# Linear attention, softmax attention and experts on eight cores: a reordered opening, and the output projection as three fp32r products of high and low parts

### Which function is being tuned?

```python
def _linear_attention(x, Wq, Wk, Wv, Wo):
    Q = phi(x @ Wq); K = phi(x @ Wk); V = x @ Wv        # 16 heads of 64, phi = elu + 1
    num = causal sum over K V^T, times Q                 # cumsum of outer products
    den = maximum(Q . cumsum(K), 1e-6)
    return (num / den).reshape(b, t, 1024) @ Wo          # Wo: 1024 x 256
def _L0_attn_ref(x, ...):
    x = x + _linear_attention(_layernorm(x, ln1_g, ln1_b), Wq, Wk, Wv, Wo)
    return x + gelu(_layernorm(x, ln2_g, ln2_b) @ Wf1) @ Wf2
def reference(x, ...):                                   # x: 2 x 2048 x 256, float32
    x = _layernorm(x + _L0_attn_ref(x, ...))
    return _layernorm(x + _L0_ffn_ref(x, ...))           # softmax attention, then top-2 of 8 experts
```

### What was edited?

The output projection takes its two operands as fp32r high and low parts and sums three products (high by high, high by low, low by high). ScalarE's copy out of the bank `turn` writes the high part, and a new VectorE subtraction from the same bank (`lower_outputs`) writes the low part; only that frees the bank. Wo is split by GpSimd between Wv and Wf1. The buffers `oT` and part of `work` go away; the parts lie in `hidden_parts`. One half of a value projection is placed between scores and the turn of keys, and the order of small pieces at the step's end is changed. In the opening, Wk is loaded in two halves, ScalarE makes the high part of the first half, the two turns of the first rows use two banks, the first key projection waits for one chunk at a time, gain and shift are loaded from ScalarE's queue and the second half of the rows from SyncE's, and products of the identity with itself (`wake`) run ahead of and behind the first turns. `qw` is loaded late into `xn`, and `ow` and `b2` at the start of the softmax stage.

```diff
-        wo = sb("wo", [P, PAIRS, D])
-        qw, kw, vw = (sb(n, [P, DC, LAT]) for n in ("qw", "kw", "vw"))
+        wo = sb("wo", [P, 2, PAIRS, D], F32R)
+        kw, vw = (sb(n, [P, DC, LAT]) for n in ("kw", "vw"))
...
+        qw = xn[:, 0, :].rearrange("p (c n) -> p c n", c=DC)
...
-        work = sb("work", [P, 8, ST])
+        work = sb("work", [P, 6, ST])
...
-        oT = work[:, 6:8, :].rearrange("p f (h s) -> p (f h) s", s=P)
...
-        proj, rest = work[:, 4:7:2, :], work[:, 5:8:2, :]
-
-        feat2 = work[:, 6:8, :]
+        proj, rest = [work[:, 4, :], qT[:, 3, :]], [work[:, 5, :], qT[:, 4, :]]
+
+        feat2 = work[:, 0:2, :]
...
+        o_parts = hidden_parts[:, :, :, :].rearrange("p m f (h s) -> p m (f h) s", s=P)
...
+        def turned_bank(k, g, c):
+
+            return NUM[1] if k == 0 and g == 0 and c else TURNED[k][c]
...
-            sp.dma_start(x_norm[:, 0:NT // 2, :], xs[:, 0:NT // 2, :]).then_inc(x_first_ld[0], 16)
-            for i, name in enumerate(("L0_attn_Wk", "L0_attn_Wq")):
-                sp.dma_start(staged(i), by_chunk(a[name])).then_inc(in_ld[i], 16)
+            for i in range(2):
+                sp.dma_start(x_norm[:, 2 * i:2 * i + 2, :], xs[:, 2 * i:2 * i + 2, :]).then_inc(x_first_ld[i], 16)
+            for loaded, cols in ((in_ld[0], slice(0, 512)), (wk_rest_ld, slice(512, 1024))):
+                sp.dma_start(staged(0)[:, :, cols], by_chunk(a["L0_attn_Wk"])[:, :, cols]).then_inc(loaded, 16)
+            sp.dma_start(staged(1), by_chunk(a["L0_attn_Wq"])).then_inc(in_ld[1], 16)
             sp.wait_ge(small_ld, SMALL)
...
-            sp.dma_start(wo[:, :, :], by_chunk(a["L0_attn_Wo"])).then_inc(w_ld, 16)
...
+            sp.wait_ge(norm_turned[0], STEPS * DC)
+            for c in range(DC):
+                sp.dma_start(qw[:, c, :].rearrange("p (h d) -> p h d", h=H), q_cols[:, c, :, 0:KPH]).then_inc(qw_ld, 16)
...
-            for dst, name in ((ln1g, "L0_attn_ln1_g"), (ln1b, "L0_attn_ln1_b")):
-                pool.dma_start(dst[:, :], a[name].rearrange("(c p) -> p c", p=P),
-                               allow_slow_non_contiguous=True).then_inc(gain_ld, 16)
...
+                    if i == 0 and half == 0:
+                        pool.wait_ge(in_split[1], 4)
...
-                    for i, (w, name) in enumerate(((wv, "L0_attn_Wv"), (wf1, "L0_attn_Wf1"), (wf2, "L0_attn_Wf2"))):
+                    for i, w, name in ((0, wv, "L0_attn_Wv"), (3, wo, "L0_attn_Wo"), (1, wf1, "L0_attn_Wf1"), (2, wf2, "L0_attn_Wf2")):
                         split_late(i, w, name)
...
-                v.wait_ge(in_ld[i], 16)
-                for c in range(DC):
-                    v.tensor_copy(w[:, 0, c, cols], staged(i)[:, c, cols]).then_inc(in_split[i], 1)
+                if i or half:
+                    v.wait_ge(in_ld[1] if i else wk_rest_ld, 16)
+                    for c in range(DC):
+                        v.tensor_copy(w[:, 0, c, cols], staged(i)[:, c, cols]).then_inc(in_split[i], 1)
...
+            def lower_outputs(g, ch, half):
+
+                v.wait_ge(o_high, g * 8 + 2 * ch + half + 1)
+                v.tensor_tensor(hidden_parts[:, 1, half, :], TR[:, :], hidden_parts[:, 0, half, :], ALU.subtract).then_inc(o_taken, 1)
+
...
                 for ch in range(NT):
                     if ch:
                         update(g, ch - 1, 1, 3 * ch - 2)
+                        lower_outputs(g, ch - 1, 0)
                     mask(g, ch, 0)
                     mask(g, ch, 1)
+                    if ch:
+                        lower_outputs(g, ch - 1, 1)
 
...
                     if ch == NT - 1:
+                        lower_outputs(g, ch, 0)
...
+                lower_outputs(g, NT - 1, 1)
...
-            s.dma_start(x_norm[:, NT // 2:NT, :], xs[:, NT // 2:NT, :]).then_inc(x_first_ld[1], 16)
+            for dst, name in ((ln1g, "L0_attn_ln1_g"), (ln1b, "L0_attn_ln1_b")):
+                s.dma_start(dst[:, :], a[name].rearrange("(c p) -> p c", p=P),
+                            allow_slow_non_contiguous=True).then_inc(gain_ld, 16)
...
+            s.wait_ge(in_ld[0], 16)
+            for c in range(DC):
+                s.activation(wk[:, 0, c, 0:512], staged(0)[:, c, 0:512], ACT.Copy).then_inc(in_split[0], 1)
...
-                s.activation(oT[:, 4 * half:4 * half + 4, :].rearrange("p f s -> p (f s)"), TR[:, :],
-                             ACT.Copy).then_inc(o_taken, 1)
+                s.activation(hidden_parts[:, 0, half, :], TR[:, :], ACT.Copy).then_inc(o_high, 1)
...
-                if n == 0:
-                    pe.wait_ge(feat_split, g * DC + DC)
                 if n == 3 and g >= 2:
                     pe.wait_ge(v2_taken, g - 1)
                 if n >= 4:
                     pe.wait_ge(k_phi, g * PAIRS + n - 3)
-                pair_projection(wk, n, Z[n % 4], k_full)
+                pair_projection(wk, n, Z[n % 4], k_full, feat_split if n == 0 else None, g * DC)
...
+                    pe.wait_ge(late_split[3], 8)
                 pe.wait_ge(o_taken, g * 8 + 2 * ch + 2)
-                project(U[:, 0:D], lambda c: oT[:, c, :], lambda c: wo[:, c, :], u_full, PAIRS)
+                for f in range(PAIRS):
+                    for i, j in ((0, 0), (0, 1), (1, 0)):
+                        last = pe.matmul(U[:, 0:D], o_parts[:, i, f, :], wo[:, j, f, :],
+                                         start=(f == 0 and i == j), stop=(f == PAIRS - 1 and i == 1))
+                last.then_inc(u_full, 1)
...
                     scores(g, ch, 0)
+                    value_products(g, ch, 1, 0)
                     if ch and not ends:
                         turn_keys(g, ch, 0)
-                    values(g, ch, 1)
+                    value_products(g, ch, 1, 1)
...
+                turn_outputs(g, NT - 1, 0)
+                if first:
+                    state_update(g, NT - 1, 1, 3 * NT - 2)
+                elif not last:
+                    next_values(g - 1)
+                turn_outputs(g, NT - 1, 1)
                 if not first and not last:
-                    next_values(g - 1)
-                turn_outputs(g, NT - 1, 0)
-                if not last:
                     state_update(g, NT - 1, 1, 3 * NT - 2)
-                turn_outputs(g, NT - 1, 1)
                 if not first:
...
+            def wake(n):
+
+                for _ in range(n):
+                    pe.matmul(U[:, 0:P], ident[:, :], ident[:, :], start=True, stop=True)
+
             pe.wait_ge(made, 3)
-            for c in range(DC):
-                turn_norm(0, 0, c, xn)
+            wake(18)
+            pe.wait_ge(var_ready[0], 1)
+            wake(8)
+            turn_norm(0, 0, 0, xn)
+            turn_norm(0, 0, 1, xn)
+            wake(8)
...
+            pool.dma_start(ec.ow[:, :], a["L0_ffn_o_w"][0:LAT, :]).then_inc(ec.ld, 16)
+            pool.dma_start(ec.b2[:, :], a["L0_ffn_b2"]).then_inc(ec.ld, 16)
```

More of the change, by code:

```diff
@@ L35 @@
 EPS_DEN = 1e-6
[L38 to L43, removed]
 class Steps:
@@ L136, in linear_attention_stage @@
         vb = sb("vb", [P, LAT])
-        ident = sb("ident", [P, P])
+        ident = ec.ident
         causal = sb("causal", [P, P])
@@ L212, in linear_attention_stage @@
         made = sem("made")
+        wk_rest_ld = sem("wk_rest_ld")
         set_up = sem("set_up")
         late_ld = sem("late_ld")
-        late_split = [sem(f"{n}_split") for n in ("wv", "wf1", "wf2")]
+        late_split = [sem(f"{n}_split") for n in ("wv", "wf1", "wf2", "wo")]
+        o_high, qw_ld = sem("o_high"), sem("qw_ld")
         feat2_split, hidden_split, hidden_used = sem("feat2_split"), sem("hidden_split"), sem("hidden_used")
         var_ready, rstd_ready, norm_ready, norm_turned, norm_taken = (
-            [sem(f"{n}{k + 1}") for k in range(4)] for n in ("var_ready", "rstd_ready", "norm_ready", "norm_turned", "norm_taken"))
+            [sem(f"{n}{k + 1}") for k in range(3)] for n in ("var_ready", "rstd_ready", "norm_ready", "norm_turned", "norm_taken"))
         keys_turned, keys_taken = sem("keys_turned"), sem("keys_taken")
@@ L274, in _ @@
             q_cols = by_chunk(a["L0_ffn_q_w"]).rearrange("p c (h d) -> p c h d", h=H)
-            for c in range(DC):
-                sp.dma_start(qw[:, c, :].rearrange("p (h d) -> p h d", h=H), q_cols[:, c, :, 0:KPH]).then_inc(w_ld, 16)
             def store_values(g):
@@ L414, in _ @@
             send_queries(pool, hand, parts[1], q_made, 2)
-        W_ALL = 16 * 5
+        W_ALL = 16 * 2
         @block.vector
@@ L543, in split_first @@
                     v.wait_ge(parts_stored, 16 * PARTS * g)
-                own.mark(v.tensor_copy(parts[0][:, 0, :], proj[:, 0, :]))
+                own.mark(v.tensor_copy(parts[0][:, 0, :], proj[0]))
                 v.wait_ge(dve, own.n)
-                own.mark(v.tensor_tensor(rest[:, 0, :], proj[:, 0, :], parts[0][:, 0, :], ALU.subtract))
+                own.mark(v.tensor_tensor(rest[0], proj[0], parts[0][:, 0, :], ALU.subtract))
             def split_others(g):
```

(46 more changed lines are left out.)

### Where does the old version spend its time?

How to read it: one execution, slowest core, us unless ns; L and a number is a source line. 1 busy time by engine, 2 the same in 40 slices (tenths; PEclk the granted TensorE clock), 3 DMA queues, 4 the chain that set the end, 5 groups by cost and what they waited for, 6 DMA issues and landing times. The chain is left out here.

```text
span 834.1 us, 13474 instructions; the slowest of 8 cores (830.3 to 834.1 us)
## 1 busy us (share of the span) xinstructions
PE 797.8 (96%) x5318; PEld 566.0 (68%) x5318; DVE 502.5 (60%) x951; ACT 356.3 (43%) x604; POOL 165.5 (20%) x249
## 2 busy tenths in 40 slices
PE   2999999999999999999999999899999999999997
PEld 2788878898878898889888785222222222279997
DVE  4744564554554554664453456978888887376556
ACT  1731144611263512263422121267777777742121
POOL 2452020003020000010300011047888000200001
PEclk9999999999999999999999999899999999999999
DMA  7511000004010000010000011233342110200000
GB/s 183 130 64 27 1 26 27 1 2 10 2 63 20 1 1 2 13 45 1 29 2 1 1 43 58 75 121 101 118 144 92 28 39 26 54 1 1 1 2 26
DMA packets 20733, 32.98 MB, mean 40 GB/s; under 512 B 7633, under 2 KB 13993, under 8 KB 20417
## 3 DMA queue, kind: packets, MB, share of 16 engines
q0 software_dynamic: 4832, 16.46, 7.2%
q1 hardware_dynamic: 14399, 15.31, 6.6%
q10 hardware_dynamic: 1440, 0.36, 0.3%
HBM read 27.43 MB, written 4.57 MB: 38 GB/s over the span
## 5 line engine op out<-in xcount | busy, mean ns | idle before, releaser
L1463 DVE TENSOR_REDUCE tops<-raw 128x1 f32<-128x1024 f32 x128 | 151.6, 1219 | 31.2 <-PE raw L1575 31.0
L1547 ACT ACTIVATE pt<-shifted 128x512 f32<-128x512 f32 x242 | 132.8, 598 | 42.3 <-PE shifted L1607 41.3
L1575 PE MATMUL raw<-ks,qs 96*128 96x512 bf16 x256 | 89.9, 390 | 7.3 <-DVE tops L1463 5.5
L1607 PE MATMUL shifted<-qs,ks 128*128 128x512 bf16 x242 | 91.6, 384 | 0.9 <-ACT pt L1547 0.7
L1607 PEld LDWEIGHTS shifted<-qs,ks 128*128 128x128 bf16 x242 | 22.7, 97 | 92.5 <-ACT pt L1547 72.0
L971 PE MATMUL num_den<-vt,work 128*128 128x65 f32 x512 | 70.6, 262 | 0.0
L971 PEld LDWEIGHTS num_den<-vt,work 128*128 128x128 f32 x512 | 66.9, 192 | 0.2
L1618 PE MATMUL av<-pt,v_all 128*9 128x512 f32 x512 | 66.9, 595 | 0.1
L857 PE MATMUL upd<-wo,work 128*128 128x256 f32 x256 | 58.1, 380 | 0.8 <-ACT work L778 0.8
L857 PEld LDWEIGHTS upd<-wo,work 128*128 128x128 f32 x256 | 47.6, 190 | 8.3 <-issue 1.4
L901 PE MATMUL acc<-wv,feat_parts 128*128 128x512 f32 x192 | 52.5, 409 | 0.0
(11 more groups left out here) (247 smaller groups left out, 1399.7 us busy)
## 6 DMA issues: line engine op xcount, KB each, us to landing
w_in<-in_L_ffn_w POOLq DMA_DIRECT2D x16, 512.0 KB, 4.9
ks<-k_parts SPq DMA_DIRECT2D x12, 288.0 KB
x<-in_x POOLq DMA_DIRECT2D x4, 512.0 KB, 4.7
x<-in_L_attn_Wf POOLq DMA_DIRECT2D x4, 512.0 KB, 4.2
x_norm<-in_x POOLq DMA_DIRECT2D x3, 512.0 KB, 5.3
k_parts<-parts SPq DMA_DIRECT2D x12, 128.0 KB, 2.3
qs<-q_parts SPq DMA_DIRECT2D x15, 72.0 KB
kT<-in_L_attn_Wk SPq DMA_DIRECT2D x1, 1024.0 KB, 11.7
```

The lines of the kernel that those rows point to most:

```text
L1463: v.tensor_reduce(tops[:, g % 2, tile, half:half + 1], S1[u % 2][:, :], axis=AX.X, op=ALU.max)\
L1547: s.activation(pt[:, r % (2 * PARTIALS), :], score_bank(r), ACT.Exp, scale=KPH ** -0.5).then_inc(exp_done, 1)
L1575: last = pe.matmul(S1[unit % 2][:, part * 512:(part + 1) * 512], qs[0:ROWS, h % KEY_SETS, tile * P:(tile + 1) * P], ks[0:ROWS, h % KEY_SET ...
L1607: pe.matmul(score_bank(r), ks[:, h % KEY_SETS, c * P:(c + 1) * P], qs[:, h % KEY_SETS, :], start=True, stop=True).then_inc(shifted_full, 1)
```

### How fast was the old version?

| | |
|---|---|
| time, median of 3 runs | 836.15 us (835.82 to 858.2) |
| the profiled execution's own time | 835.88 us |
| its span on the slowest core (cores: 830.3 to 834.1) | 834.1 us |
| PE busy | 797.8 us (96%) |
| PEld busy | 566.0 us (68%) |
| DVE busy | 502.5 us (60%) |
| ACT busy | 356.3 us (43%) |
| POOL busy | 165.5 us (20%) |
| granted TensorE clock, cores | 0.995 to 0.999 |

### What was predicted before the run?

TensorE was taken to set the pace through the opening and the four steps. From 836.15 us, minus 8 (output projection), minus 4.5 (opening), plus 3 (longer way out of the turn bank), gave 826.6 us, range 819.5 to 834.5.

### Faster or slower?

About level: a run takes 0.33% less time than it did.

The changed kernel takes 833.47 us (median; the kernel before 836.22 us): a ratio of 0.9967, 95% interval 0.9957 to 0.9978, so 2.7 us or 0.33% faster. 826.6 us was forecast. In some executions of every kernel the cores of one die show a lower granted clock and take longer; each time here is the median of all executions, each ratio, interval and span leaves those out.

What follows compares the result with a forecast made beforehand.

Steps and rivals of the forecast that it cites:

- the output projection in three products: Output projection, sixteen runs: about 8 us saved in products, against 3 us for the longer way out of the turn bank.
- The saving in the products: Output projection: 384 fp32r products in 16 runs take 48 to 52 us instead of 58.1, about 8 us less.
- the longer way out of the turn bank: ScalarE's 0.6 us copy followed by VectorE's 0.69 us subtraction, 32 times; exposed only at steps' ends, costing 3 us.
- four places at the ends of steps: Between two turns or last turn and projection, mostly first and last step: 0.7 us each, 3 us.
- The cover: Inside the chunks: three value products moved there, 0.26 us each, cover the subtraction; no cost put on them.
- The opening: Start of kernel: first key products near 13 us instead of 17.39 and at full pace, queries earlier; 4.5 us gained.
- a bound of 4.9 us: Opening: values need all of Wv, last split ending at 38.7 us; they started at 43.61, so at most 4.9 kept.
- a microsecond saved in the opening or the four steps: Opening and four steps: TensorE sets the pace, so its saved microsecond reaches the end; later stages only start earlier.
- the microsecond that the forecast allowed for those loads: Softmax stage's start: DMA issues moved there could cost a microsecond or so.
- The strongest way to the other side: Subtraction exposed at all 32 turns, 22 us, projection saves nothing: 853.7 us; slower by over 2% given 0.04.

### Why was the prediction wrong?

**The main cause.** The kernel became 2.7 us faster and not 9.6, because the output projection in three products gave nothing net, where 5 us were forecast: it saved about 8.8 us of TensorE's time on the slowest core, and the waits, the fallen clock and the split cover that came with it cost about 8.4. With the new opening alone, and the old fp32 projection, the kernel took 833.25 us, as much as with the whole change (833.47); with the new projection alone it took 837.39 us, against 836.51 for the kernel before beside it. From the first scores to the softmax stage, the stretch that holds all sixteen projections, the mean of the eight cores is 474.60 us before and 474.69 after.

**The saving in the products came out near the forecast.** Forecast: about 8 us, from fp32r products of the same width in another stage. Measured, as the time from one projection's start to the next group's start, on the slowest cores: the sixteen take 54.9 us before (3.26 to 3.56 each) and 48.8 after (2.94 to 3.07 each, but one of 4.23). That is 6.0 us, and 7.3 without the slowed one.

**The price of the longer way out of the turn bank was mis-sized.** This is the step that failed: 3 us were put on it, 0.7 us at each of four places at the ends of steps, and nothing inside the chunks. It came to about 8.4 us. Three things were in it.

- Idle TensorE, 4.4 us. Its listed waits between 45 and 515 us, leaving out those that are the same in both, are 2.6 us before and 7.2 after; with the shortest gaps counted, the difference is 4.4. The worst is at the end of the first step, 2.18 us. The forecast counted copy and subtraction; it missed that VectorE works in order, so that the 0.85 us state update, which frees the bank that the projection writes, now stands behind the subtraction. In the two middle steps the value projection for the softmax stage moved behind the first turn of outputs, and a wait of 0.92 us that it had covered came into the open each time.
- The clock, 1.3 us on the slowest core. In the gaps at the end of the first step TensorE was busy for 1.9 of 5 us, the granted clock fell to its 1.2 GHz level, and the projection behind them took 4.23 us instead of 2.96. With filler products in the gaps it took 2.98, and the stretch to the softmax stage fell to 473.0 us on all cores, 1.7 us less in the mean.
- The cover, 2.8 us. The value products that hide the subtraction inside the chunks were taken as free, since they are done anyway. But to split them in two around a turn of keys costs 0.25 us each of eleven times. With the value projection in one piece TensorE waited 4.2 us more and the stretch grew by only 1.8 to 2.1, which puts the split at 2.1 to 2.4.

On the slowest cores (core 3 before, core 1 after), with every product counted from its start to the next one's start, the terms close: -7.32 (products at full clock), +4.36 (idle), +1.27 (clock), +2.80 (split), and -1.45 beside the projections, where a turn of keys ahead of one now takes 0.41 us instead of 0.49 (eleven places) and the key products behind one 2.80 instead of 2.98 (three places). The sum is -0.34 us, the measured difference of the stretch (474.58 to 474.24). That last term was in no forecast; the trace shows it beside fp32r products and does not say why.

**The opening gave the number forecast, in part by luck.** Forecast: 4.5 us. The first scores come at 40.51 us instead of 44.98 (means of the cores), 4.47 us earlier. But the 4.5 was put just under a bound of 4.9 us, the last split of Wv at 38.7 us, and that bound did not act on any core of the changed kernel: on its slowest core Wv was there at 33.9 us, and values started at 39.3 directly behind the last query products. It is near all the same: with the new opening alone three of eight cores waited 0.8 to 2.3 us for that split.

**What reaches the end of the slowest core was not forecast.** The forecast took a microsecond saved in the opening or the four steps as a microsecond at the end. That holds only in part. The mean core's span over the timed executions fell by 3.8 us (832.57 to 828.75), the mean of the slowest by 2.7 (834.48 to 831.79; the kernel before as it ran beside the experiments). The loss is behind the start of the softmax stage, where the part to the end takes 313.1 us in the mean before and 313.9 after. It goes with the new opening: in the profiled executions of the five kernels that have it this part takes 313.7 to 314.9 us in the mean, in the three with the old opening 313.0 to 313.2, and that with the new projection alone is among the latter (313.05), though it has the late loads of `qw`, `ow` and `b2`. So the microsecond that the forecast allowed for those loads was not lost to them. The clock has a part in it: over the 64 cores of these executions, those with a granted clock of 1.00 between 515 and 540 us need 312.3 to 314.0 us for the part, those with 0.86 or less 313.4 to 317.2. But in the changed kernel the four cores with a lower clock are also the four that wait longest for the transfer of the keys (1.1 to 1.6 us; the others 0.8 or nothing), and what makes what stays open, as does why the earlier start brings more of it.

**The strongest way to the other side** did not happen: the subtraction was not exposed at all 32 turns, which would have cost 22 us. It was exposed at the ends of the steps, and that with its cover and the other moves of work was enough to use up the saving.

### What carries over to other kernels?

When an operand is to be split into two parts on its way out of a PSUM bank, price the release of the bank and not the arithmetic: list for every use what the matrix engine has left to do until the last of the engines involved is done, with whatever stands ahead or behind in that engine's order. Pieces of work moved in as cover have a price too (here 2 to 3 us for eleven splits), and a gap that lets the clock fall costs again in the work behind it. On eight cores look at each core's time between a few common events before reading the slowest one: it may be slowest for a reason that the change hardly touches.

### What was not expected of the hardware?

- The clock fell although no single wait was longer than 2.2 us: three waits of 0.92, 0.80 and 2.18 us within 6 us came ahead of it on every core of the changed kernel, and on 3 of 32 cores of the four kernels with these gaps the same three waits left it at 2.4 GHz (in the kernel with the new projection alone a stretch of 472.95 us there, against 474.4 to 475.5).
- A VectorE subtraction and a ScalarE copy that read the same PSUM bank one after the other took what they took elsewhere (0.69 and 0.60 us); the cost was in what had to wait for the second of them.
- Eight products with fp32 operands of 128 columns, run as filler, took 1.95 us and delayed nothing.
